# A gated attention and expert block: the order of the last attention steps, and when the first row addresses are read

**Profiler page.** How to read it: one execution, slowest core, us unless ns; L and a number is a source line. 1 busy time by engine, 2 the same in 40 slices (tenths; PEclk the granted TensorE clock), 3 DMA queues, 4 the chain that set the end, 5 groups by cost and what they waited for, 6 DMA issues and landing times. The chain is left out here.

```text
span 800.6 us, 34985 instructions
## 1 busy us (share of the span) xinstructions
PE 752.9 (94%) x12820; PEld 698.4 (87%) x12821; DVE 584.8 (73%) x1592; ACT 568.7 (71%) x1171; POOL 477.2 (60%) x1032
## 2 busy tenths in 40 slices
PE   5799999999999999999999999999999987888884
PEld 5689999999999999999999999999999977788884
DVE  5357777777777777777777777877777765477774
ACT  3677878777777777777777777777787743266663
POOL 3454466666666666666666666666666442277776
PEclk8999999999999999999999999999999997799997
DMA  5850011111111101111111111111100000355540
GB/s 127 238 142 20 20 35 34 32 31 31 31 31 31 31 31 31 31 31 31 31 31 31 31 31 38 31 31 33 37 23 23 22 22 28 106 172 150 150 135 28
DMA packets 50002, 43.56 MB, mean 54 GB/s; under 512 B 14488, under 2 KB 45498, under 8 KB 49946
## 3 DMA queue, kind: packets, MB, share of 16 engines
q1 hardware_dynamic: 43466, 30.14, 13.6%
q0 software_dynamic: 5536, 12.66, 4.5%
q10 hardware_dynamic: 944, 0.01, 0.1%
HBM read 28.15 MB, written 15.48 MB: 55 GB/s over the span
## 5 line engine op out<-in xcount | busy, mean ns | idle before, releaser
L453 POOL TENSOR_TENSOR probs<-probs,row_inv 128x1024 f32<-128x1024 f32 x64 | 122.0, 1906 | 46.9 <-DVE row_inv L1148 46.1
L578 ACT ACTIVATE KT<-psJ 128x512 f32<-128x512 f32 x128 | 76.2, 595 | 51.1 <-PE psJ L778 48.2
L1143 DVE TENSOR_REDUCE row_sum<-probs 128x16 f32<-128x1024 f32 x64 | 77.7, 1215 | 39.5 <-ACT probs L629 39.5
L623 ACT ACTIVATE PTs<-psT 128x512 f32<-128x512 f32 x128 | 75.9, 593 | 33.4 <-PE psT L872 33.4
L1156 DVE TENSOR_TENSOR OT_l<-psO,OT_h 128x1024 fp32r<-128x1024 f32 x64 | 78.1, 1221 | 24.7 <-ACT OT_h L616 24.6
L578 ACT ACTIVATE V<-psJ 128x512 f32<-128x512 f32 x128 | 73.2, 598 | 25.9 <-PE psJ L778 22.7
L1128 DVE TENSOR_REDUCE row_max<-psS 128x16 f32<-128x1024 f32 x64 | 75.6, 1181 | 12.3 <-PE psS L835 12.3
L629 ACT ACTIVATE probs<-probs 128x1024 f32<-128x1024 f32 x64 | 67.8, 1059 | 23.0 <-DVE probs L1135 22.9
L872 PE MATMUL psT<-ident,probs 128*128 128x128 f32 x512 | 78.8, 276 | 3.8 <-ACT PTs L623 2.6
L776 PE MATMUL psJ<-CT_h,Wk_h 96*128 96x256 f32 x256 | 77.9, 304 | 4.1 <-ACT QT L578 3.7
L489 POOL DMA_INDIRECT rows_by_expert<-rows,place_i x64 | 64.3, 1005 | 25.6 <-issue 25.6
(11 more groups left out here) (229 smaller groups left out, 2198.4 us busy)
## 6 DMA issues: line engine op xcount, KB each, us to landing
V<-rows_by_expert SPq DMA_DIRECT2D x40, 129.0 KB
QT<-rows_by_expert SPq DMA_DIRECT2D x37, 129.0 KB, 2.2
x_in<-in_x_dram SPq DMA_DIRECT2D x32, 128.0 KB, 2.1
x_res<-in_x_dram SPq DMA_DIRECT2D x32, 128.0 KB, 2.1
c_in<-in_ctx_dram SPq DMA_DIRECT2D x32, 96.0 KB, 2.2
rows_by_expert<-pad_row SPq DMA_DIRECT2D x1, 1806.0 KB, 12.0
w_sb<-in_L_ffn_w_dram SPq DMA_DIRECT2D x1, 1792.0 KB, 8.3
rows_by_expert<-rows,place_i POOLq DMA_INDIRECT x64, 2.6
```

Source lines behind the costliest of these rows:

```text
L453: pool.tensor_tensor(pr, pr, row_inv[:, p.k % 2, :].unsqueeze(2).to_broadcast([P, 16, SEQ]), ALU.mult).then_inc(s_norm, 1)
L578: act.activation(dst, psJ[n % 2][:, :], ACT.Copy).then_inc(s_jobev, 1)
L623: act.activation(PTs[:, (p.k - 1) % 2, half, :], psT[:, :], ACT.Copy).then_inc(s_ptev, 1)
L1143: dve.tensor_reduce(row_sum[:, :], pr, AX.X, ALU.add).then_inc(s_sum, 1)
```

**Old kernel.**

- Time, median of 3: 804.44 us (803.19 to 805.55)
- Profiled execution, its span: 800.6 us
- TensorE (PE) busy: 752.9 us, 94%
- VectorE (DVE) busy: 584.8 us, 73%
- ScalarE (ACT) busy: 568.7 us, 71%
- GpSimd (POOL) busy: 477.2 us, 60%
- Granted TensorE clock, 655 to 663 us: 1.00
- 670 to 680 us: 0.50
- 687.5 to 697 us: 0.64

**Computes.**

```python
x = x + jnp.tanh(g_xattn[0]) * _L0_xattn_ref(_layernorm(x), ctx_768, ...)   # 16 heads of 64
x = x + jnp.tanh(g_ffn[0]) * _L0_ffn_ref(_layernorm(x), router_w, w1, b1, w2, b2)
# _L0_xattn_ref: layer norms, q, k, v; softmax(q k / 8) v per head; out @ Wo
# _L0_ffn_ref, x of 8192 x 128, 14 experts:
logits = x @ router_w
assignments = jnp.argmax(logits, axis=-1)
weights = softmax(logits) at the assignment
hid = gelu(x @ w1[e] + b1[e])            # 128 -> 256
out = (hid @ w2[e] + b2[e]) * weights    # 256 -> 128, e = assignment
```

**Patch.** On ScalarE, in step D64, the two copies of transposed probabilities come ahead of the router's exponential, and in D65 the attention output's copy comes ahead of the second norm. On TensorE, in D64, the first transposes come ahead of the filler, two fillers are dropped, and the value sums of D65 come ahead of the rank products. On SyncE the first 16 row addresses are read in one go ahead of the wait for the scatters. All reads of table entries, on every engine, are made without a range check at run time.

```diff
@@ entries
-                tab[0:1, bass.ds(first, count)], engines=[engine], min_val=0, max_val=most)
+                tab[0:1, bass.ds(first, count)], engines=[engine], min_val=0, max_val=most,
+                skip_runtime_bounds_check_because="the table's entries are clamped where they are worked out")
@@ block.sync
+            sp.wait_ge(s_pad, 32)
+            sp.wait_ge(s_pv, PAIRS)
+            sp.wait_ge(s_row_tab, 1)
+            first_starts = entries(mybir.EngineType.SP, row_tab, 0, RING, E * REGION)
+
             for i in range(2):
                 sp.wait_ge(s_scat[i], 32 * (GROUPS // 2))
-            sp.wait_ge(s_pad, 32)
-
-            sp.wait_ge(s_pv, PAIRS)
-            sp.wait_ge(s_row_tab, 1)
...
-            load_trip(0, RING)
+            for i in range(RING):
+                load_rows(i, first_starts[i], i, 0)
@@ block.scalar
             values_high(D64)
-            route_exp(D64)
             probs_out(D64, 0)
             probs_out(D64, 1)
+            route_exp(D64)
             values_high(D65)
+            attn_out(D65)
             norm_x2(D65)
-            attn_out(D65)
             norm_T(D65, psJ[1])
@@ block.tensor
             router(D64, 1)
+            probs_T(D64, 0)
             spin(3, psJ[0])
-            probs_T(D64, 0)
-            spin(2, psJ[0])
             probs_T(D64, 1)
+            value_sums(D65)
             rank(D64, 1)
-            value_sums(D65)
             spin(3, psJ[0])
             out_proj(D65)
```

More of the change, by code:

```diff
@@ L352, in _ @@
             run(sp, step)
-            for i in range(2):
-                sp.wait_ge(s_scat[i], 32 * (GROUPS // 2))
             sp.wait_ge(s_pad, 32)
@@ L359, in _ @@
             sp.wait_ge(s_row_tab, 1)
+            first_starts = entries(mybir.EngineType.SP, row_tab, 0, RING, E * REGION)
+            for i in range(2):
+                sp.wait_ge(s_scat[i], 32 * (GROUPS // 2))
             def load_rows(t, r, i, trips):
```

**Outcome.** Run time went down by 0.54%.

| | Before | After | Ratio, 95% interval |
|---|---|---|---|
| Time, first comparison | 804.44 us | 799.49 us | 0.9946 (0.9926 to 0.9966) |
| Time, second comparison (below) | 803.37 us | 797.17 us | 0.9933 (0.9910 to 0.9955) |
| Profiled execution, its span | 800.6 us | 795.0 us | |

A forecast was written before the change was run, and what follows sets the result against it. It took VectorE as the limit before the last subtraction and GpSimd's scatters as the pace after the first rows. Terms 1.8 + 1.5 + 0.3 + 0.6 = 4.2 us, 804.4 to 800.2 us, range 798.0 to 802.4.

The forecast's parts named there:

- that term, 1.8 us: Group 31's last half: with ScalarE's copies ahead, VectorE's subtraction starts 1.7 to 2.0 us earlier; counted as 1.8 us.
- a risk, with fewer fillers: TensorE's clock falls earlier and reading 16 addresses outlasts the wait: some 5 us lost, ending at 806; slower 0.03.
- SyncE's read and checks behind the last scatter, 1.5 us: Last scatter's landing to first row transfer: reading early fits in the wait, some 0.3 us stay; 1.5 us gained.
- Shorter pauses between loop turns, 0.3 us: Loop turns after the first rows: dropped range checks shorten pauses, but TensorE isn't the limit there; 0.3 us gained.
- TensorE's clock in the first tiles, 0.6 us: First tiles: a shorter TensorE pause before the rows may keep its clock up; 0.6 us gained, an estimate.

The follow-up runs named there:

- first comparison: The whole change against the kernel before: 799.49 us against 804.44 us, ratio 0.9946 (0.9926 to 0.9966).
- second comparison: The whole change again, beside its two halves on one chip, against the kernel before: 797.17 us against 803.37 us, ratio 0.9933 (0.9910 to 0.9955).

**Why the prediction was right, and where it was off.**

**The main cause.** The gain has two parts, and the larger one measured is the order of the last attention steps. With that order alone the kernel took 800.02 us against 803.37 us, a ratio of 0.9961 (0.9945 to 0.9977) or 3.1 us, where the whole change beside it gave a ratio of 0.9933 or 5.4 us. The other part is the early read with the dropped range checks, 2.7 us on top of that order (1.2 to 4.2). In an earlier comparison of four runs on another chip the order alone had come out level, 0.9994 (0.9972 to 1.0016), so that the order is the larger part is likely and not certain. The mechanism is the one that the prediction named: ScalarE's copies of the probabilities had stood behind an exponential whose input VectorE delivered late, TensorE waited 2.30 us for them, and VectorE's last subtraction, from which roots, routing, places and the last scatter follow, waited for the value sums behind them. With the copies first and the value sums ahead of the rank products, that subtraction starts 9.63 us after the last sum of probabilities, instead of 11.64 us.

**Both engines' orders are needed.** The prediction took ScalarE's and TensorE's new orders as one step. With ScalarE's order alone, the value sums still queued behind the rank products and the subtraction started at 10.64 us: half of the 2.0 us.

**The size of that term, 1.8 us, was too small.** The prediction counted 1.8 us for the subtraction's earlier start, and against the one trace that it had read that is right: 2.0 us. But that trace was a lucky one. All four traces of kernels with the old order have TensorE's 2.30 us wait, and in three of them the clock fell right behind it. The value sums then took 1.98 to 1.99 us instead of 1.16 us and the subtraction started at 12.46 to 12.92 us. The new order kept the full clock there in four traces of four. Over these eight traces the subtraction gains 2.7 us (a mean of 12.37 us against 9.63 us), and the last scatter 3.2 us (31.76 against 28.58 us), close to the 3.1 us of time. The prediction had seen the clock only as a risk, with fewer fillers; as far as eight traces tell, the wait that was taken away was the greater danger to it. What the two dropped fillers do by themselves was not measured.

**SyncE's read and checks behind the last scatter, 1.5 us: right.** The prediction took them off the way from the scatter's landing to the first row transfer. From the last scatter's issue to the first row transfer it was 4.42 us before and 2.90 us after. With the range checks dropped alone it was 3.34 us, so 1.1 us of this comes from the checks, and 0.4 us from the early read. One detail was off: the prediction priced only the read of four addresses, 0.50 us, and had the read of 16 fit in the wait. That read takes 1.24 us and ends about when the last scatter lands. In the chain of after it is itself what ends last, behind TensorE's transposes of the table.

**Shorter pauses between loop turns, 0.3 us: too small.** The prediction had TensorE's pauses in the tile stage nearly hidden by GpSimd's output scatters. That these scatters pace this stage was right, 1.29 us from one to the next as a median, and the pauses fell by far more than the time did, from 10.6 us in four to 5.3 us. But the pace had held small gaps, since some tiles came late. The 77 scatters took 99.58 to 99.87 us in the four traces with range checks and 98.51 to 98.99 us in the five without, 1.0 us between their means.

**TensorE's clock in the first tiles, 0.6 us as an estimate: right in kind, and larger.** The prediction had a shorter pause of TensorE before the rows keep its clock up. In both traces of the whole change the granted clock is 1.00 from 685 to 700 us, where before had 0.50 from 690 to 695 us. From the first row transfer to the first output scatter it took 8.76 and 8.79 us, against 10.04 us. With the order alone TensorE paused 2.45 and 2.53 us before the rows, about as long as before (2.56 us), the clock was 0.50 from 690 to 695 us, and it stayed at 10.02 and 10.07 us; with the read and checks alone it was 9.56 and 8.96 us. With ScalarE's order alone the rows came as late as before, but TensorE's fillers ran slower and ended later, so that it paused only 1.15 us; the clock was 1.00 from 690 to 700 us, and it took 9.09 us. So in all three traces with a long pause the lower clock followed. But a short pause is no warrant: with the checks alone dropped it was 1.13 us, and the clock still fell to 0.71 from 695 to 700 us, with 9.93 us. Faster issue of the rows is in these figures too and was not taken apart.

**The sum.** 4.2 us was forecast, and 4.95 us lie between the medians of the first comparison. The traces would make more of it: 3.2 us to the last scatter, 1.5 us to the first row transfer, 1.3 us to the first output scatter and 1.0 us in the scatters' pace are 7.0 us, and the two tails are 6.3 and 7.4 us shorter than that of before. So three of the four terms were smaller than the traces have them, while the times show less than the traces do; that the forecast came within 0.7 us of the measured time is in part luck. One execution's tail is no measure of the mean by itself: in the first trace of the whole change the last scatter's issue came at 27.59 us, in the second and with the order alone at 28.90 us, and that 1.3 us was the clock, not the change: the ten fillers ahead of the last rank products took 1.88 us there and 2.48 us in the second, and the small products around them were faster too. How much the read and checks give by themselves stays loosely known: 1.0 us alone, with an interval that holds zero, and 2.7 us (1.2 to 4.2) on top of the order. Why the former is less than the 2.6 us that its two tails show against before isn't settled; the slow value sums of its runs and the scatter of the first 650 us are candidates that were not tried.

**What to carry to other kernels.**

Where a pipeline drains, each engine's program order decides what waits: look for an instruction that waits for a late input while work whose input is long there stands behind it, and follow the wait across engines, since a swap on one engine may only move the queue to the next. Count a TensorE wait like the 2.3 us here at more than its length, because the work behind it may run at half the clock; one profile may happen not to show that. Reading a table into registers has its own price in a latency chain, and run-time range checks can be most of it, as they were here: 1.1 of 1.5 us. Where fillers stand ahead of work that something waits for, count them at the lower clock: 16 of them took 3.78 us instead of 2.05 us.

**What the runs showed of the hardware.**

**The clock falls behind the same wait in some executions and not in others.** With the old order the 64 value sums behind TensorE's 2.30 us wait took 1.16 us in one trace and 1.98 to 1.99 us in three, though TensorE had been busy 2.3 of the same 4 us around the wait in the two that were compared. The whole change, the same program twice, had a mean granted clock of 0.69 and 0.77 from 670 to 675 us and of 0.65 and 0.50 from 675 to 680 us. The Trainium skill (TensorE: Matmul & The Clock Gate, "The HAM clock gate") says that the gate's bookkeeping runs freely and doesn't start anew with a kernel, so that the point of switching varies from run to run. By that, one trace can't price a wait's effect on the clock, and these traces agree.

**On SyncE a range check costs more than reading the address.** A read of 4 addresses took 0.50 us the first time and 0.30 us as a median, and one of 16 took 1.24 us, so some 0.08 us an address at the median of 4 and at 16. This price holds for SyncE's queue alone: on TensorE's a read of 5 entries took 1.25 to 1.37 us. Each range check took 0.15 us in a register operation and 0.02 us in an assertion. In the chain of before, four of them with their gaps filled the 1.1 us from 686.58 to 687.67 us.

**Rows issued faster didn't reach TensorE faster.** Without addresses to read in between, the first eight row transfers were issued in 4.45 us instead of 5.86 us. TensorE's third tile still started 4.11 us after the first row transfer, against 3.81 us before. The second transfer took 3.11 us in the chain of after, where TensorE stood still for 1.28 us before its second tile; the third took 2.12 us in the chain of before. The traces don't show whether the faster issue is the cause.

**GpSimd's rows understate its pace.** Each output scatter shows about 0.98 us of work, but they start 1.29 us apart as a median, and that spacing is what sets the stage. The Trainium skill (Perfetto Trace Analysis, "GPSIMD Engine Instruction") advises timing such instructions by the distance from start to start; the traces agree.
